# The first expert layer as one planned stage in two token halves, and weight sums of the routed layers on VectorE inside the third layer

## What was changed

Stage B becomes `first_experts`: one block in the manner of the last layers. It has 80 tiles again, 40 for each half of the tokens, and a plan of its own. Layer norm (in four pieces), logits, routing (`TopOneRoute`) and dispatch are done half by half; the weights are issued at the start of the stage; rows are scattered straight from `XM`. The bias of the first expert matmul is folded into the weights (`FoldedBias`: normalised rows have sum zero, so one row of them carries a constant one), and ScalarE reads the sums with a relu where VectorE added the bias. The first half's results are combined while the second half's tiles run. The set-up of stage C (`GcnSetup`) is done inside stage B. In stage C VectorE adds the shared weights of stage D at the turns of its pipeline in place of GpSimd, which still issues the loads and stores; loads that opened stage D are issued in stage C. A few loads that broadcast one row to 127 partitions are split in two.

```diff
--- before.py
+++ after.py
...
+class GcnSetup:
...
+        dve.wait_ge(self.loaded, 144)
+        link(dve.tensor_reduce(fmax, fusion, AX.X, ALU.max))
+        dve.tensor_scalar(fusion, fusion, fmax, None, ALU.subtract).then_inc(self.shifted, 1)
+        yield
+        dve.wait_ge(self.exp_done, 1)
+        link(dve.tensor_reduce(fsum, fusion, AX.X, ALU.add))
+        link(dve.reciprocal(finv, fsum))
+        link(dve.tensor_tensor(fusion, fusion, self.slot_group[:, :], ALU.mult))
+        link(dve.tensor_reduce(slot_w, fusion, AX.X, ALU.add))
+        link(dve.tensor_tensor(slot_w, slot_w, finv, ALU.mult))
+        yield
+        link(dve.tensor_reduce(deg, self.adj[:, :, :], AX.X, ALU.add))
+        yield
+        link(dve.tensor_scalar(deg, deg, 1.0, None, ALU.add))
+        link(dve.tensor_scalar(zero, deg, 0.0, None, ALU.is_equal))
+        dve.tensor_tensor(deg, deg, zero, ALU.add).then_inc(self.deg_ready, 1)
+        link(dve.tensor_scalar(zero, zero, -1.0, 1.0, ALU.mult, ALU.add))
+        yield
+        dve.wait_ge(self.sqrt_done, 1)
+        link(dve.reciprocal(dinv, deg))
+        link(dve.tensor_tensor(dinv, dinv, zero, ALU.mult))
...
+            next_weights.load(sp)
...
+            for t in range(D_WAYS):
+                next_weights.load_tile(sp, t)
...
-            if combine_next is not None:
-                combine_next(pool)
+            next_weights.combine(pool)
...
-            software_pipeline(dve, [None, pick_slots, conv1, None, None, None, turn_s, conv2, add], NG)
+            software_pipeline(dve, [None, pick_slots, conv1, None, None, None, turn_s, conv2, add], NG,
+                              at_turn=lambda turn: next_weights.add_shared(dve, turn))
...
-        pool.wait_ge(self.shared_in, 64)
-        pool.tensor_tensor(ws[:, :, :, :], ws[:, :, :, :], bcast(eye2[:, :, :].unsqueeze(1), [P, LAYERS, 2, MID]),
-                           ALU.add).then_inc(self.shared_ready, 1)
-        pool.tensor_tensor(bias[:, :, :], bias[:, :, :], bcast(self.shared_bias[:, :].unsqueeze(1), [P, ROUTES, LAYERS * 2]),
-                           ALU.add).then_inc(self.shared_ready, 1)
         pool.wait_ge(self.shared_ready, 2)
         pool.dma_start(self.of_route[:, :, LAYERS * LAYER_COLS:TILE_COLS].rearrange("r p c -> p r c"),
                        bias[:, :, :]).then_inc(self.bias_stored, 16)
         for i, (layer, c) in enumerate(pieces):
             if i + 1 < len(pieces):
                 load(i + 1)
-            pool.wait_ge(self.w_in[i % 2], 16 * (i // 2 + 1))
             w = self.w[i % 2][:, :, :]
-            shared = ws[:, layer, :, :].rearrange("p c f -> p (c f)").unsqueeze(1)
-            pool.tensor_tensor(w, w, bcast(shared, [P, n, LAYER_COLS]), ALU.add).then_inc(self.combined, 1)
             pool.wait_ge(self.combined, i + 1)
             dst = self.of_route[c * n:(c + 1) * n, :, layer * LAYER_COLS:(layer + 1) * LAYER_COLS]
             pool.dma_start(dst.rearrange("r p f -> p r f"), w).then_inc(self.stored[i % 2], 16)
-    def all_stored(self, eng):
-        eng.wait_ge(self.bias_stored, 16)
-        for u in range(2):
-            eng.wait_ge(self.stored[u], 16 * LAYERS * W_CUTS // 2)
+    def add_shared(self, dve, turn):
+        ws, bias, n = self.ws, self.bias, ROUTES // W_CUTS
+        i = turn - 2
+        if turn == 1:
+            dve.wait_ge(self.shared_in, 64)
+            dve.tensor_tensor(ws[:, :, :, :], ws[:, :, :, :], bcast(self.eye2[:, :, :].unsqueeze(1), [P, LAYERS, 2, MID]),
+                              ALU.add).then_inc(self.shared_ready, 1)
+            dve.tensor_tensor(bias[:, :, :], bias[:, :, :], bcast(self.shared_bias[:, :].unsqueeze(1), [P, ROUTES, LAYERS * 2]),
+                              ALU.add).then_inc(self.shared_ready, 1)
+        if 0 <= i < LAYERS * W_CUTS:
+            if i == 0:
+                dve.wait_ge(self.shared_ready, 2)
+            dve.wait_ge(self.w_in[i % 2], 16 * (i // 2 + 1))
+            w = self.w[i % 2][:, :, :]
+            shared = ws[:, i // W_CUTS, :, :].rearrange("p c f -> p (c f)").unsqueeze(1)
+            dve.tensor_tensor(w, w, bcast(shared, [P, n, LAYER_COLS]), ALU.add).then_inc(self.combined, 1)
+    def load(self, sp):
+        for buf, name in ((self.route[:, :], "L1_ffn_route_id"), (self.wi[:, :], "L1_ffn_Wi"), (self.bi[:, :], "L1_ffn_bi"),
+                          (self.wo[:, :, :], "L1_ffn_Wo")):
+            sp.dma_start(buf, self.g_in[name]).then_inc(self.loaded, 16)
...
-    "B": Experts("B", "L0_ffn", 1, 512, L0_CAPACITY, "relu", E * L0_CAPACITY // P),
+    "B": Experts("B", "L0_ffn", 1, 512, L0_CAPACITY, "relu", all_tiles(1)),
...
+class FoldedBias:
...
+        for q in range(self.PARTS + 1):
+            if q == 0:
+                dve.wait_ge(self.logits.loaded, self.logits.loads)
+                w, row = self.logits.gate[:, :], self.logits.gate_b[:, :]
+            else:
+                dve.wait_ge(self.loaded, self.n_loads)
+                w, row = self.part(self.w_up, q - 1), self.part(self.first_row, q - 1)
+            link(dve.tensor_tensor(w, w, row, ALU.subtract))
+            dve.tensor_copy(w[0:1, :], row[0:1, :]).then_inc(self.ready, 1)
+            yield
...
+class TopOneRoute:
...
+class ReluRun(ExpertRun):
...
+        def up(t):
+            if t == 0:
+                self.fold.all_folded(pe)
+            e = experts.of(t, 0)
+            if t >= 2:
+                pe.wait_ge(self.act_ready, t - 1)
+            nc.tensor.matmul(self.pUp[t % 2][:, 0:m.hidden], self.xT[t % 2],
+                             self.w_up[:, bass.ds(e, 1), :].rearrange("p o f -> p (o f)"),
+                             start=True, stop=True)._wait_ge(self.xT_ready, t + 1).then_inc(self.up_done, 1)
+        def turn_h(t):
+            pe.wait_ge(self.act_ready, t + 1)
+            if t >= 1:
+                pe.wait_ge(self.hT_ready, t)
+            for c, (f0, nf) in enumerate(m.chunks):
+                last = nc.tensor.transpose(self.pH[:, c * P:(c + 1) * P], self.act_h[t % 2][:, f0:f0 + nf], self.ident[:, :])
+            last.then_inc(self.h_turned, 1)
+        def down(t):
+            e = experts.of(t, 1)
+            if t % 2 == 0 and t >= 2:
+                pe.wait_ge(self.down_read, t // 2)
+            for c in range(C):
+                last = nc.tensor.matmul(self.pY[:, (t % 2) * D:(t % 2 + 1) * D], self.hT[t % 2][:, c, :],
+                                        self.w_down[:, bass.ds(e, 1), c, :].rearrange("p o d -> p (o d)"),
+                                        start=(c == 0), stop=(c == C - 1))
+                if c == 0:
+                    last._wait_ge(self.hT_ready, t + 1)
+            last.then_inc(self.down_done, 1)
+        return phases(None, turn, None, up, None, turn_h, None, down)
...
+        def relu(t):
+            act.wait_ge(self.up_done, t + 1)
+            if t >= 2:
+                act.wait_ge(self.h_turned, t - 1)
+            nc.scalar.activation(self.act_h[t % 2][:, :], self.pUp[t % 2][:, 0:m.hidden], ACT.Relu).then_inc(self.act_ready, 1)
...
+        def read(t):
+            p = t // 2
+            v = p % 2
+            if p == 0:
+                dve.wait_ge(self.loaded, self.n_loads)
+                dve.wait_ge(self.zeroed, 1)
+            if p >= 2:
+                dve.wait_ge(self.y_ready, p - 1)
+            for i in range(2):
+                e = experts.of(2 * p + i, 1)
+                last = dve.tensor_tensor(self.yc[v][:, i, :], self.pY[:, i * D:(i + 1) * D],
+                                         self.b_down[:, bass.ds(e, 1), :].rearrange("p o f -> p (o f)"), ALU.add)
+                if i == 0:
+                    last._wait_ge(self.down_done, 2 * p + 2)
+            last.then_inc(self.down_read, 1)
+        def finish(t):
+            p = t // 2
+            u, v = p % self.SLOTS, p % 2
+            cc, yy, zeros = self.yc[v][:, :, :], self.y[u][:, :, :], self.zeros[:, :, :]
+            no_number, finite = self.no_number[v][:, :, :], self.finite[v][:, :, :]
+            self.slot_free(dve, p)
+            dve.wait_ge(self.down_read, p + 1)
+            for i in range(2):
+                last = dve.tensor_scalar(cc[:, i, :], cc[:, i, :], self.weight[u][:, i:i + 1], None, ALU.mult)
+            link(last)
+            dve.tensor_scalar(yy, cc, 1e4, -1e4, ALU.min, ALU.max)
+            dve.tensor_tensor(no_number, cc, cc, ALU.not_equal)
+            link(dve.scalar_tensor_tensor(finite, cc, 0.0, zeros, ALU.mult, ALU.is_equal))
+            link(dve.copy_predicated(yy, no_number, zeros))
+            dve.copy_predicated(yy, finite, cc).then_inc(self.y_ready, 1)
+        return {8: read, 10: tails, 11: finish}
...
+def plan_relu(plan, pace):
+    n, slots, f = all_tiles(1), ExpertRing.SLOTS, 2.35
+    up = 3 * f + 1.0
+    due = [0, up - 2 * f + 0.87, up - 2 * f + 1.43, up, up + 0.91, up + f + 0.99, up + f + 1.73, up + 2 * f + 1.44, up + 2 * f + 2.4,
+           up + 2 * f + 5.7, up - f]
+    for t in range(n):
```

(125 more changed lines are left out.)

946 lines of the change are left out of this document (315 added, 631 removed).

## The program it belongs to

```python
def _L0_ffn_ref(h, gate_w, gate_b, w1, b1, w2, b2):      # second layer, stage B: top one of E = 8, hidden 512
    C = max(1, math.ceil(1.25 * T / E))
    logits = x @ gate_w + gate_b
    probs = jax.nn.softmax(logits, axis=-1)
    idx = jnp.argmax(probs, axis=-1)
    prb = jnp.take_along_axis(probs, idx[:, None], axis=1)[:, 0]
    one_hot = jax.nn.one_hot(idx, E, dtype=jnp.float32)
    pos = (jnp.cumsum(one_hot, axis=0) * one_hot).sum(-1).astype(jnp.int32) - 1
    kept = pos < C
    ...
    hmid = jax.nn.relu(jnp.einsum('ecd,edf->ecf', buf, w1) + b1[:, None, :])
    ybuf = jnp.einsum('ecf,efd->ecd', hmid, w2) + b2[:, None, :]
    y_tok = ybuf[idx, pos_g] * (prb * kept)[:, None]
    return jnp.nan_to_num(y, nan=0.0, posinf=10000.0, neginf=-10000.0)

def _L1_gnn_ref(x, adj, W1, b1, W2, b2, fusion_w):       # third layer, stage C: five node groups, two convolutions each
    norm_w = jax.nn.softmax(fusion_w)
    ...
        h = _graph_conv(x_g, adj_g, W1[g], b1[g])        # degrees, dinv * A * dinv, relu
        out_g = _graph_conv(h, adj_g, W2[g], b2[g])
        fused = fused.at[:, idx, :].add(norm_w[g] * out_g)

def _L1_ffn_ref(x, route_id, Wi, bi, Wr, br, Ws, bs, Wo, bo):   # fourth layer, stage D: 16 routes, two layers of 256
    h = jax.nn.relu(flat @ Wi.T + bi)
    for l in range(n_layers):
        ...                                              # shared: h @ Ws[l].T + bs[l]; routed: h @ Wr[l, e].T + br[l, e]
        h = jax.nn.relu(shared + routed + h)
    out = h @ Wo.T + bo
```

## The kernel as it stood

| | us |
|---|---|
| median of the timed runs | 2141.3 |
| the profiled execution | 2153.12 |
| its span in the profile | 2151.3 |
| TensorE busy (PE) | 1627.5 (76%) |
| VectorE busy (DVE) | 1236.5 (57%) |
| GpSimd busy (POOL) | 992.3 (46%) |
| ScalarE busy (ACT) | 928.3 (43%) |
| mean granted clock of TensorE | 0.851 |

### Its profile

One profiled execution on the slowest core, in us unless ns is written; L12 is line 12 of the kernel. 1 busy time (PEld: TensorE's weight loads), 2 busy tenths in 40 slices (PEclk: granted clock), 3 DMA queues, 4 the chain that ended last, 5 costly groups with the idle time before them and its releaser, 6 DMA issues. The chain is left out here.

```text
span 2151.3 us, 39689 instructions
## 1 busy us (share of the span) xinstructions
PE 1627.5 (76%) x10754; PEld 1315.3 (61%) x10754; DVE 1236.5 (57%) x3922; ACT 928.3 (43%) x2416; POOL 992.3 (46%) x999
## 2 busy tenths in 40 slices
PE   3999975029992589699977565999689986874782
PEld 1777764017771479599954353777567665753672
DVE  5999965118996576645558865322862227721443
ACT  1444432213330434244458553666656545621341
POOL 3999930744441550011100176776127761377663
PEclk9999975559996689899998666999889977975897
DMA  9970030511112561066652012222312232121634
GB/s 211 282 175 2 2 69 5 173 34 42 54 49 81 153 220 25 16 188 189 190 150 72 9 53 70 77 82 80 94 36 82 75 106 62 54 78 56 193 94 139
DMA packets 214613, 205.80 MB, mean 96 GB/s; under 512 B 47488, under 2 KB 179037, under 8 KB 213001
## 3 DMA queue, kind: packets, MB, share of 16 engines
q1 hardware_dynamic: 188729, 145.10, 25.6%
q0 software_dynamic: 25680, 58.17, 8.1%
HBM read 121.10 MB, written 87.02 MB: 97 GB/s over the span
## 5 line engine op out<-in xcount | busy, mean ns | idle before, releaser
L2716 POOL DMA_INDIRECT dram_H_result<-Z_y,Z_place x144 | 143.0, 993 | 141.8 <-DVE Z_y L2702 106.1
L2571 POOL DMA_INDIRECT dram_F_result<-Z_y,Z_place x144 | 142.5, 990 | 140.0 <-ACT Z_y L2541 107.2
L2333 POOL DMA_INDIRECT dram_F_rows<-Z_XM,Z_F_rows x128 | 124.3, 971 | 160.2 <-DVE Z_F_rows L2292 119.7
L2556 DVE TENSOR_TENSOR Z_act_h<-Z_h,psum 128x341 f32<-128x341 f32 x144 | 73.6, 511 | 174.7 <-PE psum L2484 159.0
L801 POOL TENSOR_TENSOR all_X<-all_X,all_L_ffn_bo 128x128 f32<-128x128 f32 x64 | 29.1, 455 | 258.5 <-DVE D_lnb L120 258.5
L2333 POOL DMA_INDIRECT dram_H_rows<-Z_XM,Z_H_rows x128 | 122.9, 960 | 40.7 <-issue 38.0
L116 DVE BATCH_NORM_STATS2 all_STATS<-all_X 128x6 f32<-128x128 f32 x512 | 121.0, 284 | 34.9 <-DMA all_X<-in_x 7.7
L1556 POOL DMA_INDIRECT dram_B_result<-B_y,B_place x80 | 78.5, 981 | 129.4 <-DVE B_y L1543 90.2
L2695 DVE TENSOR_TENSOR Z_h<-psum,Hw_b_down 128x128 f32<-128x128 f32 x144 | 40.3, 291 | 161.3 <-PE psum L2646 72.6
L2504 PEld LDWEIGHTS psum<-Fw_w_down,Z_hT 128*128 128x128 f32 (+1 forms) x864 | 112.1, 196 | 32.8 <-issue 12.0
L2504 PE MATMUL psum<-Fw_w_down,Z_hT 128*128 (+1 forms) x864 | 125.9, 283 | 7.2 <-ACT Z_y L2541 5.2
(11 more groups left out here) (424 smaller groups left out, 4762.7 us busy)
## 6 DMA issues: line engine op xcount, KB each, us to landing
D_wt<-dram_D_weights SPq DMA_DIRECT2D x64, 514.0 KB, 3.5
dram_F_rows<-all_blank SPq DMA_DIRECT2D x1, 9504.0 KB, 55.6
dram_H_rows<-all_blank SPq DMA_DIRECT2D x1, 9504.0 KB, 77.4
Z_xt<-dram_F_rows SPq DMA_DIRECT2D x72, 132.0 KB, 2.3
Z_xt<-dram_H_rows SPq DMA_DIRECT2D x72, 132.0 KB, 2.4
D_w<-in_L_ffn_Wr POOLq DMA_DIRECT2D x8, 1024.0 KB, 6.2
dram_D_weights<-D_w POOLq DMA_DIRECT2D x8, 1024.0 KB, 5.0
Z_part<-dram_F_result SPq DMA_DIRECT2D x32, 256.0 KB, 3.0
```

What stands on the lines that cost most here:

```text
L2333: pool.indirect_dma_start(self.rows.rearrange("n c -> (n c)").unsqueeze(1), bass.IndirectOffsetOnAxis(ap=self.ROWS[:, t, k:k + 1], axis=0) ...
L2571: pool.indirect_dma_start(self.result, bass.IndirectOffsetOnAxis(ap=self.place[v][:, t % 2:t % 2 + 1], axis=0), self.y[u][:, t % 2, :], No ...
L2716: pool.indirect_dma_start(self.result, bass.IndirectOffsetOnAxis(ap=self.place[v][:, i:i + 1], axis=0), self.y[u][:, i, :], None, bounds_c ...
```

## Measured

Run time went down by 3.6%.

| | before | after |
|---|---|---|
| median us | 2141.36 (4 runs, 2132.53 to 2144.39) | 2062.02 (4 runs, 2056.36 to 2069.64) |
| ratio to before, 95% interval | | 0.9638 (0.9593 to 0.9684) |
| profiled execution us | 2153.12 | 2058.32 |
| its span us | 2151.3 | 2056.5 |

The account below looks back on a forecast made before the run. The prediction took the first expert layer to be bound by parts waiting for one another, with TensorE setting the tiles' pace. Gains of about 100, 8 and 3 us made 111: 2141 - 111 = 2030 us, range 1998 to 2066 us.

Parts of the forecast that it names:

- The sum for this layer: First expert layer: 86 + 209 + 17 = 312 us instead of 413, a gain of about 100 us.
- half of the 171 us ahead of the tiles: First expert layer: of 51 + 29 + 91 = 171 us before the first tile, about 86 us stay.
- 209 us for the tiles: First expert layer: the 80 tiles and their matmuls are kept, TensorE needs 2.34 us a tile, so 209 us stay.
- 17 us behind the tiles: First expert layer: of the 33 us of combine behind the last tile, about 17 us stay.
- logits and routing of the second half: First expert layer: these, with normalising and dispatch of the second token half, go beside the first half's tiles.
- the way to a slower kernel: Fixed engine order makes tiles take 4.0 us instead of 2.6, losing 112 us: about 2153 us; slower by over 0.5%: 0.02.
- the moved set-up of the third layer: Third layer: set-up of degrees and fusion weights is done beside the tiles and leaves the path, 8 us gained.
- the early loads of the fourth layer: Fourth layer: loads issued early give about 3 us.
- the one that counted nothing for the additions of the shared weights: Third layer: eight additions move from GpSimd to VectorE, which gains about what it gets; TensorE sets the pace, nothing counted.

## Afterwards

### Why the prediction was right, and where its sum missed

**The time and the way were right.** 2030 us was forecast, with 1998 to 2066 us as the range; 2062.0 us was measured, near the upper end. The kernel is 79 us faster, where 111 us were summed.

**The main cause of the gain is that the work on one half of the tokens in the first expert layer now runs beside the work on the other half.** With that overlap taken out and all other new parts kept, the kernel took 2140.6 us, a ratio of 0.999 (0.995 to 1.003) to the old one, and the layer 404.7 us instead of 314.2. With the scatter of the second half alone put ahead of the first tile it took 2106.4 us. In the traces of both kernels the clock fell more often in the third layer than in that of the changed one, so the layer's own times are the better measure: overlap is worth 404.7 - 314.2 = 90.5 us, and the new parts without it (bias in the weights, relu on ScalarE, weight loads at the start) 409.3 - 404.7 = 4.6 us.

**The sum for this layer came within 2 us, with some luck.** Three misses cancel. The prediction said that half of the 171 us ahead of the tiles would stay, 86 us; 92 us did, partly because the logits of a group of four tiles took 3.5 us in the first half where they took 2.45 in the old kernel. It kept 209 us for the tiles; they took 201 us, and with no overlap at all 200 us, so this gain of 8 us, which was not counted, comes from the new parts; which one is not shown. It kept 17 us behind the tiles; 21 us were measured. The sum said 312 us, the trace says 314. It also had one overlap in the wrong place: logits and routing of the second half were to run beside the first half's tiles. They run beside the first half's sends, ahead of the first tile, and only the sends of the second half and the first combine run beside tiles. That the fixed order would slow the tiles to 4.0 us each, the way to a slower kernel, did not happen: they took 201 / 80 = 2.5 us.

**The set-up and the early loads of the later layers came out near what was counted.** No run takes either out alone. 8 us were counted for the moved set-up of the third layer: its first addition to X came 47.9 us after its start instead of 56.0. About 3 us were counted for the early loads of the fourth layer, and 5 us were gained between the last addition to X of the third layer and the fifth layer.

**The step that failed is the one that counted nothing for the additions of the shared weights.** It said that VectorE gains there about what it gets and that TensorE sets the pace. Both halves are true as averages: VectorE's 18.2 us of additions stand against 17.3 us that GpSimd's additions had cost it in two lines (16 times 1541 - 691 ns and 16 times 922 - 692 ns), and TensorE is busy for 36 of every 40 us. But the program puts each engine's work in a fixed order, and TensorE's next matmuls wait until VectorE has read a group's sums and added them to X. An addition of 2.28 us ahead of that made TensorE wait 2.0 us in the mean, 2.2 at most, in each second group, which then took 11.46 us instead of 9.26. With the additions back on GpSimd the kernel took 2040.25 us instead of 2062.02; with additions of one column per route, which leave out nearly all of their work, it took 2024.9 us. So they cost about 37 us on VectorE and about 15 us on GpSimd. Put alone into the old kernel, the part made it 0.63% (0.33 to 0.94%) slower.

**More than half of that cost is TensorE's clock.** In the changed kernel the granted clock fell three times from 1.00 to 0.50 (from 2.4 to 1.2 GHz) between 725 and 787 us, for 10 to 14 us each, in a stretch in which TensorE was held up for about 2 us at a time. With each addition cut in two, TensorE was just as little busy (36.45 of 40 us) but waited for 0.9 us in the mean and never longer than 1.1 us; the clock stayed up until the pipeline drained and the time was 2039.9 us. From first to last addition to X the layer took 152.8 us with whole additions, 136.0 with halves and 124.7 with one column: 11 us are the additions themselves and 17 us the clock. How often it falls is not fixed by the code. In two other kernels with the same third layer, traced once each, it fell five and six times, and the stretch took 160.9 and 172.5 us; the old kernel had two falls in it as well. The Trainium skill (TensorE: Matmul & The Clock Gate, HAM oscillation) describes a clock that falls at waits that come back in each turn of a loop, with its price paid every time. The traces here agree in part: the first three of the six waits of the changed kernel left the clock at 1.00, and each of the other three was followed by a fall.

**Why the forecast was not nearer.** 22 of the 32 missing us are this step. The other 10 us are not shown to have a cause and lie within what executions of one kernel differ by: the profile from which the sum was made took 2153 us and was subtracted from a median of 2141 us, and executions of the old kernel range from 2132 to 2154 us.

### What to carry to other kernels

When work moves to an engine that has time to spare on average, look at what stands behind it in that engine's order, and who waits for that: VectorE, busy for 27 to 29 of 40 us, still delayed TensorE by nearly the full length of each inserted instruction. If it has to go there, cut it into pieces; here two halves in place of one whole gave back 22 us with nearly the same work (19.4 us of VectorE instead of 18.2). And where a layer is a chain of blocks in which TensorE idles (here 124 us of dispatch and combine), look at running one half of the data beside the other: here that took 79 us from ahead of the tiles and 13 us from behind them, and the tiles took at most 2 us more. When a time is to be explained, compare the layer that was changed by marks in both traces: another layer, of the same code, took 20 us longer in one kernel than in another, as the clock fell six times in it and not three.

### What the runs showed of the hardware that was not expected

- At nearly the same busy time of TensorE in 40 us, its granted clock was 0.87 in the kernel with waits of 2.0 us in the mean (36.09 us busy, 231 matmuls) and 1.00 in the one with waits of 0.9 us (36.45 us busy, 263 matmuls). In the 40 us before, both were at 1.00 with 36.31 and 36.45 us busy.
- Beside GpSimd's additions of 128 x 2048 elements, VectorE's additions and multiplications of two operands in SBUF took 1882, 997 and 916 ns in the mean instead of 691 to 692 ns; one with an operand in PSUM took 675 ns, as without them. In the old kernel C_z was hit most (1541 ns), with the additions back on GpSimd in the changed kernel C_f (1882 ns); that this goes by where GpSimd's instruction falls is likely, but not shown. The Trainium skill (SBUF — State Buffer, SBUF: two separate sides) says that a VectorE instruction with two SBUF inputs and a GpSimd instruction that reads SBUF exclude each other for the whole of an instruction; the rows agree as far as means can show it.
- Without the set-up ahead of it, the third layer's first adjacency load became the next limit: its issue began at 615.84 us, and TensorE waited 6.1 us for it, until 622.88 us.
